# Weighted values of an attention kernel: the four diagonal key blocks in one go, in three packed slots, and a plan with other durations

## The chip, the cores and the metric

The kernel runs on one core of a Trainium2 chip. The metric is the device time of one execution in microseconds (us); lower is better. The kernel before took 1519.29 us, the median of three runs (1517.33 to 1524.02). All profiles are of one execution. Engines are named as in the profile: PE is TensorE's matmuls, PEld its weight loads, DVE VectorE, ACT ScalarE, POOL GpSimd, SP SyncE.

## What is computed

Two transformer layers on x of shape (4, 1024, 256), float32, 16 heads of 16. In each layer an attention and a feed-forward part read the same normalised rows, and both are added to x. Cut to what matters here:

```python
def _L0_attn_ref(x, Wq, bq, Wk, bk, Wv, bv, Wo, bo):
    ...
    scores = jnp.einsum('bhqd,bhkd->bhqk', Q, K) / scale
    causal = jnp.tril(jnp.ones((S, S), dtype=bool))
    scores = jnp.where(causal, scores, jnp.float32(-jnp.inf))
    attn = jax.nn.softmax(scores, axis=-1)
    out = jnp.einsum('bhqk,bhkd->bhqd', attn, V)
    ...
def _L1_attn_ref(x, Wq, Wk, Wv, Wo):
    ...
    scores = scores * mask
    attn = jax.nn.softmax(scores / T ** 0.5, axis=-1)
    out = jnp.einsum('bhts,bshd->bthd', attn, v).reshape(B, T, H * Dh)
...
x = x + _L0_attn_ref(xn, ...) + _L0_ffn_ref(xn, ...)
xn = _layernorm(x, axis=-1)
x = x + _L1_attn_ref(xn, ...) + _L1_ffn_ref(xn, ...)
```

The first feed-forward part is a mixture of 32 small experts with the best two taken, the second a matmul with the signs of its weights.

## The kernel before

The work is cut into eight stages, one per batch element and layer (`STAGES`), and each stage's attention into four groups of four heads (`NG`, `GH`). Per group the steps are:

- **max**: TensorE multiplies queries and keys (L1211, with a mask by L1214 on the diagonal) into banks of `WB`, and VectorE takes the largest of each row (L1049). They are negated, split in three bf16 parts, transposed and sent by a DMA into the rows below the queries, so that the second product already has the maximum subtracted.
- **st**: TensorE multiplies keys by queries (L1236, mask L1239) into one of three banks of `ST`. A unit is at most 512 columns; a group has 38 units, over two halves of 512 queries. Half 0 has key blocks 0 to 3, all on the diagonal, with 512, 384, 256 and 128 columns that count; half 1 has four full blocks and then four on the diagonal with the same widths. That makes 12 blocks a group, numbered 0 to 11 (`PVS`).
- **exp**: ScalarE takes the exponential of a unit (L816) from `ST` into a slot of `PT`. There are three slots (`PT_SLOTS`), each of one key block for four heads, used in turn.
- **pv**: TensorE multiplies the slot by the values (L1258) into `O`, four heads beside each other at `tile_position` (0, 32 j), each in its own 32 columns of the array. The operands are float32, so each matmul has two passes in the profile. A **go** of values is what stands without other work between: before, two blocks, (0, 1), (2, 3) and so on, six gos a group.
- **ocopy**, **out**: after the last block of a half ScalarE copies `O` (L825), TensorE transposes the copy (L1266), VectorE divides by the row sums.

Between these stand the steps of the next stage (its projections of queries and keys `qk`, feed-forward parts `hU`, `gT`, `ffn`) and the maxima of later groups. The order on every engine comes from a planner, `plan()`, which is run when the program is built: each step has a duration (`cost`), a due time and the steps it waits for, and `run_plan` lists the steps by them. Each engine then runs its list in that order; semaphores hold it where data or room is missing. The lines that the change touches are the durations in `plan()`, `exponentials` and `weighted_values`. In the kernel before, the slot of a block and the wait for it are

```python
q = (k * NG + g) * NPV + v
if u == PV_FIRST[v] and q >= PT_SLOTS:
    act.wait_ge(*pv_done.upto(0, q - PT_SLOTS + 1))
```

so block v waits for the values of the block three before it, and the go on TensorE waits for the exponentials of its second block.

Of the kernel before, what the change touches and what calls it, by code (L numbers as in the profile page):

```python
# [8 lines left out]
ACT = mybir.ActivationFunctionType  # L9
AX = mybir.AxisListType  # L10

P = 128
# [61 lines left out]

def chunk(c):
    return c % 2, c // 4, c // 2 % 2
# [20 lines left out]
def plan():  # L97
# [27 lines left out]
    for k, (b, l) in enumerate(STAGES):  # L125
# [11 lines left out]
        for i in range(4):  # L137
            src = [("sp", ("load", k))] if l == 0 else [("dve", ("wo", old, i))]
            job("dve", ("stats", k, i), 850, at(0.01 * i), src)
# [5 lines left out]
        for i in range(4):  # L145
            prev = [("pe", ("xT", k, i - 2))] if i >= 2 else []

            gone = []
            if k:
                gone = [("pe", ("v", k - 1, 3)), ("pe", ("qk", k - 1, NW - 1)), ("pe", ("ffn", k - 1, 3))]  # L150
                gone += [("pe", ("hU", k - 1, NT - 1)), ("pe", ("router", k - 1))] if STAGES[k - 1][1] == 0 else []
            if old >= 0:
                prev = prev + [("dve", ("wo", old, 3))]
            job("dve", ("norm", k, i), 820, at(0.05 + 0.01 * i), [("dve", ("root", k))] + prev)
            job("pe", ("xT", k, i), 460, at(0.05 + 0.01 * i), [("dve", ("norm", k, i))] + gone, PE_LAG)
            job("act", ("xT", k, i), ac(512), at(0.05 + 0.01 * i), [("pe", ("xT", k, i))])
# [3 lines left out]
        for c in range(NW):  # L160
# [6 lines left out]
            if (k, c) in ROTATED:  # L167
                i = ROTATED.index((k, c))
                used = [("pool", ("rope",) + ROTATED[i - 1])] if i else [("dve", ("qk", 0, NW // 2 - 1))]
                job("act", ("swap", k, c, 0), 690, due, [("pe", ("qk", k, c))] + used)  # L170
                job("act", ("swap", k, c, 1), 690, due, [("pe", ("qk", k, c))] + used)
                job("act", ("qk", k, c), 690, due, [("act", ("swap", k, c, i)) for i in range(2)] + slot)
                job("pool", ("rope", k, c), 3850, due, [done])
                done = ("pool", ("rope", k, c))
            else:
                job(done[0], done[1], 3100 if l == 0 else ac(512), due, [("pe", ("qk", k, c))] + slot)
# [14 lines left out]
        if l == 0:  # L191
# [5 lines left out]
            for j, cost in enumerate((3400, 2400, 3150)):  # L197
                job("dve", ("moe", k, j), cost, at(0.24 + 0.03 * j), [done] + held)
                done = ("dve", ("moe", k, j))
            job("act", ("moe", k), 500, at(0.3), [done])  # L200
            job("dve", ("moe", k, 3), 4500, at(0.33), [("act", ("moe", k)), ("dve", ("gate",))])
# [29 lines left out]
        for g in range(NG):  # L231
            gs = t0 + g * tg
            turn = (k, g - 1) if g else ((k - 1, NG - 1) if k else None)
            for i, (seg, qb, j, n, wd, diag) in enumerate(MAXU):
# [21 lines left out]
            for u, (half, kb, j, n, w) in enumerate(EXPU):  # L256
# [12 lines left out]
                if u == PV_FIRST[v]:  # L269
                    o = (k * NG + g) * NPV + v - PT_SLOTS  # L270
                    free = [("pe", ("pv", o // NPV // NG, o // NPV % NG, o % NPV | 1))] if o >= 0 else []
                free += [("act", ("exp", o // NEX // NG, o // NEX % NG, o % NEX)) for o in last_u]
                job("act", ("exp", k, g, u), ac(n * w), due, [("pe", ("st", k, g, u))] + free)

            for v in range(1, NPV, 2):
                half, kb = PVS[v]
                due = gs + tg * PV_LAST[v] / NEX - 500
                cost = 250 + sum(4 * (BANK - max(j - 4 * half, 0) * P) / 2.4 for j in (kb - 1, kb))
                free = []
                if kb == 1 and m + half >= 1:  # L280
                    o = m + half - 1
                    free = [("act", ("ocopy", o // 2 // NG, o // 2 % NG, o % 2))]
                if k or g or v > 1:
                    o = (k * NG + g) * NPV + v - 2
                    free.append(("pe", ("pv", o // NPV // NG, o // NPV % NG, o % NPV)))
                job("pe", ("pv", k, g, v), cost, due, [("act", ("exp", k, g, PV_LAST[v]))] + free
                    + ([(emptier(("v", k)), ("v", k, i)) for i in range(4)] if g == 0 and v == 1 else []), PE_LAG)
            for t in range(2):
# [6 lines left out]
                job("dve", ("out", k, g, t), 1250 + 1000 * l, due, [("pe", ("out", k, g, t))] + gone  # L295
# [103 lines left out]
def build(nc, a, out):  # L399
    ctx = ExitStack()  # L400
    with ctx:
# [302 lines left out]
        def _(act):  # L704
# [102 lines left out]
            def exponentials(k, g, u):  # L807
# [293 lines left out]
        def _(pe):  # L1101
# [140 lines left out]
            def weighted_values(k, g, last):  # L1242
                half = PVS[last][0]
                pe.wait_ge(*exp_done.upto(k, g * NEX + PV_LAST[last] + 1))
                if PVS[last][1] == 1:
# [4 lines left out]
                if g == 0 and last == 1:  # L1250
# [87 lines left out]
```

## Time and profile before

| what | before |
|---|---|
| median of 3 runs (lowest to highest) | 1519.29 us (1517.33 to 1524.02) |
| the profiled execution, its own time | 1520.53 us |
| its span, first to last instruction | 1518.4 us |
| mean granted TensorE clock in it | 0.984 |
| instructions | 27171 |

The profiled execution's time is 2.1 us over its span, which lies ahead of the first and behind the last instruction, and 1.2 us over the median. A row of a group names line, engine, operation, output and inputs, the count, then busy time and the mean duration of one; durations of matmuls overlap, so what a matmul costs is read from the distance of starts.

### The profile page before, as it was taken

Reading aid. Unit: us, or ns where it says so; the run is one execution under the profiler, and the core shown is the slowest. Engines: PE = TensorE matmul, PEld = TensorE weight load, DVE = VectorE, ACT = ScalarE, POOL = GpSimd, SP = SyncE. Lnnn points to the kernel's source line nnn. Section 1 sums busy time; section 2 is a strip of 40 time slices with the busy share of each in tenths; the row PEclk is TensorE's granted clock in tenths of the full one; section 3 lists DMA queues with packets and bytes.
Section 4 is the critical chain, followed back from the end, with each engine's and each line's share of the span. In section 5 each row is a group of like instructions: output and inputs, shape, how many; then the busy total and the mean of one; then the engine's idle time right before and its main releaser. Section 6 shows DMA issues by size and latency. Waiting matters only on the chain.

```text
span 1518.4 us, 27171 instructions
## 1 busy us (share of the span) xinstructions
PE 1450.5 (96%) x10398; PEld 814.2 (54%) x10398; DVE 1066.4 (70%) x2434; ACT 916.9 (60%) x1761; POOL 336.6 (22%) x303
## 2 busy tenths in 40 slices
PE   6799999999999999998999989999999999999997
PEld 4365455655457554654555645556554655457444
DVE  6957865778686778578667687477777678785851
ACT  3546656466665756566565565754757576664674
POOL 5333333030202202125140053500302130201000
PEclk9699999999999999999999999999999999999999
DMA  7221030300303030410300502103030300303000
GB/s 216 56 53 33 2 84 2 73 14 2 85 4 82 2 85 2 99 43 1 85 2 5 137 1 53 33 2 84 2 85 2 84 2 2 85 14 100 2 2 28
DMA packets 44096, 66.29 MB, mean 44 GB/s; under 512 B 7328, under 2 KB 18880, under 8 KB 43968
## 3 DMA queue, kind: packets, MB, share of 16 engines
q1 hardware_dynamic: 43968, 64.56, 17.8%
q8 instruction: 83, 1.36, 0.4%
q14 instruction: 45, 0.37, 0.1%
HBM read 9.23 MB, written 4.19 MB: 9 GB/s over the span
## 4 chain that ended last, share of the span: by engine, by line
PE 83%; DVE 9%; ACT 5%; issue 2%; POOL 1%; DMA 0%; ACTq 0%; DVEq 0%
PE WB L1111 25%; PE O L1258 16%; PE WB L1211 16%; PE ST L1236 14%; PE ST L1239 4%; PE WB L1214 3%; ACT PT L816 3%; DVE mxa L1049 2%; PE WB L1266 2%; DVE suffix L983 1%; PE WB L1136 1%; PE WB L1177 1%; DVE mxb L1049 1%; PE WB L1274 1%; DVE attn L1083 1%
## 5 line engine op out<-in xcount | busy, mean ns | idle before, releaser
L816 ACT ACTIVATE PT<-ST 128x512 f32<-128x512 f32 (+1 forms) x1216 | 625.0, 581 | 269.1 <-PE ST L1239 218.7
L1049 DVE TENSOR_REDUCE mxa<-WB 128x1 f32<-128x512 f32 (+3 forms) x864 | 528.4, 663 | 155.3 <-PE WB L1214 99.8
L1236 PE MATMUL ST<-QS,KS 99*128 99x512 bf16 (+3 forms) x1536 | 432.8, 329 | 18.8 <-ACT PT L816 14.2
L1211 PE MATMUL WB<-KS,QS 96*128 96x512 bf16 (+3 forms) x1536 | 432.1, 332 | 8.7 <-ACT proj L732 3.7
L1258 PE MATMUL O<-PT,Vaug 128*17 128x512 f32 (+3 forms) x3072 | 285.0, 489 | 4.7 <-ACT PT L816 4.0
L1049 DVE TENSOR_REDUCE mxb<-WB 128x1 f32<-128x384 f32 (+3 forms) x352 | 212.9, 635 | 48.1 <-PE WB L1214 47.6
L1236 PEld LDWEIGHTS ST<-QS,KS 99*128 99x128 bf16 x1536 | 146.7, 98 | 171.8 <-ACT PT L816 65.5
L1211 PEld LDWEIGHTS WB<-KS,QS 96*128 96x128 bf16 x1536 | 146.8, 98 | 145.7 <-DVE mxa L1049 31.5
L1214 PE MATMUL WB<-negmask,identb 128*128 128x128 bf16 x1024 | 198.9, 221 | 0.0
L1239 PE MATMUL ST<-negmaskT,identb 128*128 128x128 bf16 x1024 | 198.0, 220 | 0.0
L1258 PEld LDWEIGHTS O<-PT,Vaug 128*17 128x17 f32 x3072 | 70.4, 96 | 155.7 <-issue 102.4
L1214 PEld LDWEIGHTS WB<-negmask,identb 128*128 128x128 bf16 x1024 | 101.1, 99 | 32.3 <-issue 7.3
L665 POOL TENSOR_TENSOR proj<-proj,parts 128x512 f32<-128x512 f32 x60 | 69.2, 1157 | 216.8 <-ACT parts L782 216.8
L1239 PEld LDWEIGHTS ST<-negmaskT,identb 128*128 128x128 bf16 x1024 | 100.6, 98 | 28.3 <-issue 1.5
L647 POOL TENSOR_TENSOR x<-x,brow 128x512 f32<-128x512 f32 x32 | 42.1, 1314 | 311.5 <-DVE xn L932 311.5
L672 POOL TENSOR_TENSOR parts<-proj,parts 128x512 bf16<-128x512 f32 x60 | 69.5, 1162 | 49.3 <-ACT parts L787 49.3
L694 POOL TENSOR_TENSOR ev<-later_v,e_all 128x544 f32<-128x544 f32 x16 | 17.8, 1111 | 267.5 <-DVE attn L1083 219.8
L1111 PE MATMUL WB<-xT,w_k 128*128 128x512 f32 x128 | 65.5, 636 | 9.3 <-DVE Vaug L1041 8.8
L1111 PE MATMUL WB<-xT,w_q 128*128 128x512 f32 x128 | 62.1, 608 | 2.3 <-DVE mxa L1049 1.2
L1111 PE MATMUL WB<-w_u,xT 128*128 128x512 f32 x128 | 61.7, 607 | 0.0
L1111 PE MATMUL WB<-w_v,ghT 128*128 128x256 f32 x256 | 61.7, 384 | 0.0
L1111 PE MATMUL WB<-w_o,xn 128*128 128x256 f32 x256 | 60.6, 385 | 0.1
(148 smaller groups left out, 1440.0 us busy)
## 6 DMA issues: line engine op xcount, KB each, us to landing
QS<-parts SPq DMA_DIRECT2D x96, 256.0 KB, 4.5
KS<-parts SPq DMA_DIRECT2D x96, 256.0 KB, 4.6
x<-in_x SPq DMA_DIRECT2D x4, 1024.0 KB, 5.6
out<-x SPq DMA_DIRECT2D x8, 512.0 KB, 3.0
QS<-nmT SPq DMA_DIRECT2D x32, 24.0 KB
w_q<-in_w_q SPq DMA_DIRECT2D x2, 256.0 KB, 6.0
w_k<-in_w_k SPq DMA_DIRECT2D x2, 256.0 KB, 6.0
cos<-in_cos SPq DMA_DIRECT2D x1, 512.0 KB, 5.4
```

The costliest lines, as they stand in the source:

```text
L647: pool.tensor_tensor(xs, xs, row, ALU.add).then_inc(biased.sem, 1)
L665: pool.tensor_tensor(unit_slot(k, c), unit_slot(k, c), parts[:, 0, kind, hf * BANK:(hf + 1) * BANK], ALU.subtract).then_inc(rest1.sem, 1)
L672: pool.tensor_tensor(parts[:, 2, kind, tok], unit_slot(k, c), parts[:, 1, kind, tok], ALU.subtract).then_inc(part3.sem, 1)
L816: act.activation(PT[:, q % PT_SLOTS, j:j + n, 0:wd], src, ACT.Exp, scale=float(SCALE[STAGES[k][1]])).then_inc(exp_done.sem, 1)
L1049: dve.tensor_reduce(dst, bank, AX.X, ALU.max).then_inc(emptied, 1)
L1111: mm = pe.matmul(dst, lhsT, rhs, start=(i == 0), stop=(i == len(pairs) - 1))
L1211: mm = pe.matmul(bank[:, q * wd:(q + 1) * wd], QS[0:KR, h + qb * P:h + (qb + 1) * P], KS[0:KR, h + seg * BANK:h + seg * BANK + wd], start= ...
L1214: mm = pe.matmul(bank[:, (q + 1) * wd - P:(q + 1) * wd], identb[:, :], negmask[:, :], start=False, stop=True)
L1236: mm = pe.matmul(ST[:, o + i * wd:o + (i + 1) * wd], KS[0:KM, h + kb * P:h + (kb + 1) * P], QS[0:KM, h + q0:h + q0 + wd], start=True, stop ...
L1239: mm = pe.matmul(ST[:, o + i * wd:o + i * wd + P], identb[:, :], negmaskT[:, :], start=False, stop=True)
L1258: mm = pe.matmul(O[32 * j:32 * j + VA, BANK - cols:BANK], Vaug[:, kb, h * VA:(h + 1) * VA], PT[:, slot, j, 0:cols], start=(kb == 0), stop= ...
L1266: mm = pe.transpose(bank[:, n * P:(n + 1) * P], OT[:, t, n * P:(n + 1) * P], ident[:, :])
```

## The change

The gos become (0, 1, 2, 3), (4, 5), (6, 7) and (8, 9, 10, 11): four a group. The four blocks of a diagonal take three slots: the 128 columns of the fourth stand behind the 384 of the second (`BANK - P` columns into its slot). A group takes ten slots in place of twelve. A slot is free when the whole go that last used it is done. And the durations by which the planner sets the order are other ones. The diff, cut to its core:

```diff
+GOES = [(0, 1, 2, 3), (4, 5), (6, 7), (8, 9, 10, 11)]
+GO_OF = {v: go for go in GOES for v in go}
+SEAT, NSEAT = {}, 0
+for go in GOES:
+    for i, v in enumerate(go[:3]):
+        SEAT[v] = (NSEAT + i, 0)
+    if len(go) == 4:
+        SEAT[go[3]] = (NSEAT + 1, BANK - P)
+    NSEAT += min(len(go), 3)
+GO_AT = {SEAT[v][0]: GO_OF[v] for v in range(NPV)}
+def go_before(k, g, place):
+    o = (k * NG + g) * NSEAT + place - PT_SLOTS
+    return None if o < 0 else (o // NSEAT // NG, o // NSEAT % NG, GO_AT[o % NSEAT][-1])
...
-            job("dve", ("stats", k, i), 850, at(0.01 * i), src)
+            job("dve", ("stats", k, i), 740, at(0.01 * i), src)
...
-            job("dve", ("norm", k, i), 820, at(0.05 + 0.01 * i), [("dve", ("root", k))] + prev)
+            job("dve", ("norm", k, i), 1080, at(0.05 + 0.01 * i), [("dve", ("root", k))] + prev)
...
-                job(done[0], done[1], 3100 if l == 0 else ac(512), due, [("pe", ("qk", k, c))] + slot)
+                job(done[0], done[1], 3020 if l == 0 else ac(512), due, [("pe", ("qk", k, c))] + slot)
...
-            for j, cost in enumerate((3400, 2400, 3150)):
+            for j, cost in enumerate((3000, 2400, 2600)):
...
-            job("dve", ("moe", k, 3), 4500, at(0.33), [("act", ("moe", k)), ("dve", ("gate",))])
+            job("dve", ("moe", k, 3), 3500, at(0.33), [("act", ("moe", k)), ("dve", ("gate",))])
...
-                job("dve", ("max", k, g, i), n * wd / 0.96 + 125, due, [("pe", ("max", k, g, i))]
-                    + ([("dve", ("split",) + before[1:])] if before else []))
+                job("dve", ("max", k, g, i), n * wd / 0.96 + 100, due, [("pe", ("max", k, g, i))]
+                    + ([("dve", ("split",) + before[1:])] if before else []), 90.0)
...
-            job("dve", ("split", k, g), 1400 + 750 * l, gs - 0.2 * tg, last + ([("act", before)] if before else [])
+            job("dve", ("split", k, g), 1200 + 250 * l, gs - 0.2 * tg, last + ([("act", before)] if before else [])
...
-                job("act", ("exp", k, g, u), ac(n * w), due, [("pe", ("st", k, g, u))] + free)
+                job("act", ("exp", k, g, u), ac(n * w) - 55, due, [("pe", ("st", k, g, u))] + free, 115.0)
-            for v in range(1, NPV, 2):
+            for go in GOES:
+                v = go[-1]
...
-                job("dve", ("out", k, g, t), 1250 + 1000 * l, due, [("pe", ("out", k, g, t))] + gone
+                job("dve", ("out", k, g, t), 950 + 1050 * l, due, [("pe", ("out", k, g, t))] + gone
...
-                if u == PV_FIRST[v] and q >= PT_SLOTS:
-                    act.wait_ge(*pv_done.upto(0, q - PT_SLOTS + 1))
+                place, behind = SEAT[v]
+                old = go_before(k, g, place)
+                if u == PV_FIRST[v] and old:
+                    act.wait_ge(*pv_done.upto(old[0], old[1] * NPV + old[2] + 1))
...
-                act.activation(PT[:, q % PT_SLOTS, j:j + n, 0:wd], src, ACT.Exp,
+                slot = ((k * NG + g) * NSEAT + place) % PT_SLOTS
+                act.activation(PT[:, slot, j:j + n, behind:behind + wd], src, ACT.Exp,
...
-                for v in (last - 1, last):
+                for v in go:
                     kb = PVS[v][1]
-                    slot = ((k * NG + g) * NPV + v) % PT_SLOTS
+                    place, behind = SEAT[v]
+                    slot = ((k * NG + g) * NSEAT + place) % PT_SLOTS
...
-                                       PT[:, slot, j, 0:cols], start=(kb == 0), stop=(kb == 4 * half + 3), tile_position=(0, 32 * j))
+                                       PT[:, slot, j, behind:behind + cols], start=(kb == 0), stop=(kb == 4 * half + 3), tile_position=(0, 32 * j))
```

In the planner a step exp that opens a slot now waits for the go given by `go_before`, and a step pv for the exponentials of the go's last block. Further down in the program all lines move by 18 to 23; L816 becomes L837, L1211 L1232, L1236 L1257, L1258 L1281.

How the order moves is shown at two places. The first is TensorE's list in the last stage, second group of heads, blocks 8 to 11 (`KS,QS` into `WB` are maxima of a later group, into `ST` score units; a row is one matmul or, with x4, four equal ones, and the two passes are not told apart). Before, the go of blocks 8 and 9 with what stands around it:

```order
L1211 MATMUL WB<-KS,QS 128x128
L1214 MATMUL WB<-negmask,identb 128x128
L1258 MATMUL O<-PT,Vaug 17x512 x4
L1258 MATMUL O<-PT,Vaug 17x384 x4
L1211 MATMUL WB<-KS,QS 128x512 x2
L1236 MATMUL ST<-QS,KS 128x128
```

and further down the go of blocks 10 and 11:

```order
L1211 MATMUL WB<-KS,QS 128x256
L1214 MATMUL WB<-negmask,identb 128x128
L1258 MATMUL O<-PT,Vaug 17x256 x4
L1258 MATMUL O<-PT,Vaug 17x128 x4
L1236 MATMUL ST<-QS,KS 128x512
```

With the change, the only go of that diagonal, up to the next score unit:

```order
L1257 MATMUL ST<-QS,KS 128x512
L1260 MATMUL ST<-negmaskT,identb 128x128
L1281 MATMUL O<-PT,Vaug 17x512 x4
L1281 MATMUL O<-PT,Vaug 17x384 x4
L1281 MATMUL O<-PT,Vaug 17x256 x4
L1281 MATMUL O<-PT,Vaug 17x128 x4
L1232 MATMUL WB<-KS,QS 128x512
L1232 MATMUL WB<-KS,QS 128x256
L1235 MATMUL WB<-negmask,identb 128x128
```

```order
L1232 MATMUL WB<-KS,QS 128x256
L1235 MATMUL WB<-negmask,identb 128x128
L1289 MATMUL WB<-ident,OT 128x128 x4
L1257 MATMUL ST<-QS,KS 128x512
L1260 MATMUL ST<-negmaskT,identb 128x128
```

The values of blocks 8 and 9 have moved behind the last score unit of the group and two of the next group, together with those of 10 and 11. Between the two pieces of the change stand two more maxima of 256 columns with their masks.

The second place is ScalarE's list at the end of the same group, with the semaphores that each row waits for (`pv_done` is the values' signal, `st_full` a score unit's). Before:

```order
L816 ACTIVATE PT<-ST 128x384 [waits pv_done,st_full]
L816 ACTIVATE PT<-ST 128x384 [waits st_full] x3
L816 ACTIVATE PT<-ST 128x2x256 [waits pv_done,st_full]
L816 ACTIVATE PT<-ST 128x2x256 [waits st_full]
L816 ACTIVATE PT<-ST 128x4x128 [waits pv_done,st_full]
L816 ACTIVATE PT<-ST 128x512 [waits pv_done,st_full]
L825 ACTIVATE OT<-O 128x512 [waits bank_full,pv_done]
L816 ACTIVATE PT<-ST 128x512 [waits st_full] x3
```

With the change:

```order
L837 ACTIVATE PT<-ST 128x384 [waits pv_done,st_full]
L837 ACTIVATE PT<-ST 128x384 [waits st_full] x3
L837 ACTIVATE PT<-ST 128x2x256 [waits pv_done,st_full]
L837 ACTIVATE PT<-ST 128x2x256 [waits st_full]
L837 ACTIVATE PT<-ST 128x4x128 [waits pv_done,st_full]
L846 ACTIVATE OT<-O 128x512 [waits bank_full,pv_done]
L837 ACTIVATE PT<-ST 128x512 [waits pv_done,st_full]
```

The copy of `O` has moved ahead of the next group's first exponential, and both wait for the diagonal's go.

## Rows read from the trace of the kernel before

**Rows 1.** The page, parts 1 and 4: busy time; the chain by engine and line.

```profile
PE 1450.5 (96%) x10398; PEld 814.2 (54%) x10398; DVE 1066.4 (70%) x2434; ACT 916.9 (60%) x1761; POOL 336.6 (22%) x303
...
PE 83%; DVE 9%; ACT 5%; issue 2%; POOL 1%; DMA 0%; ACTq 0%; DVEq 0%
PE WB L1111 25%; PE O L1258 16%; PE WB L1211 16%; PE ST L1236 14%; PE ST L1239 4%; PE WB L1214 3%; ACT PT L816 3%; DVE mxa L1049 2%; PE WB L1266 2%; DVE suffix L983 1%; PE WB L1136 1%; PE WB L1177 1%; DVE mxb L1049 1%; PE WB L1274 1%; DVE attn L1083 1%
```

**Rows 2.** Table of stretches: window and length, busy time per engine, granted clock, DMA.

```profile
0.00:100.00 100.00, 76.49 (x301) 43.46 (x302) 75.21 (x173) 43.62 (x60) 40.46 (x48) 0.86 0.37 104
...
700.00:800.00 100.00, 95.66 (x627) 50.61 (x627) 71.38 (x160) 59.62 (x113) 36.49 (x30) 0.97 0.15 33
...
1200.00:1300.00 100.00, 99.23 (x723) 58.22 (x726) 73.30 (x179) 63.87 (x127) 22.41 (x21) 1.00 0.19 42
```

**Rows 3.** The page, part 5: the groups of the values' matmuls.

```profile
L1258 PE MATMUL O<-PT,Vaug 128*17 128x512 f32 (+3 forms) x3072 | 285.0, 489 | 4.7 <-ACT PT L816 4.0
```

**Rows 4.** Timeline of PE around one go: start, length, line, shapes, count.

```profile
581.18 0.38 PE L1236 MATMUL ST<-QS,KS 99*128 99x512 bf16 x1
581.40 0.22 PE L1239 MATMUL ST<-negmaskT,identb 128*128 128x128 bf16 x1
581.46 0.38 PE L1211 MATMUL WB<-KS,QS 96*128 96x512 bf16 x1
...
581.77 0.62 PE L1258 MATMUL O<-PT,Vaug 128*17 128x512 f32 x4
...
582.21 0.61 PE L1258 MATMUL O<-PT,Vaug 128*17 128x512 f32 x4
...
582.64 0.61 PE L1258 MATMUL O<-PT,Vaug 128*17 128x512 f32 x4
...
583.07 0.61 PE L1258 MATMUL O<-PT,Vaug 128*17 128x512 f32 x4
...
583.61 0.48 PE L1111 MATMUL WB<-w_f,xT 128*128 128x256 f32 x1
```

**Rows 5.** Waits of PE, 110 to 1440 us: total, times, longest; fourteen rows.

```profile
PE ST L1236 <- ACT PT L816: 13.3, 21, 1.8
PE WB L1211 <- ACT proj L732: 3.7, 5, 1.1
PE O L1258 <- ACT PT L816: 3.1, 10, 0.5
...
PE WB L1274 <- DVE attn L1083: 0.2, 1, 0.2
```

**Rows 6.** Last stage, second group, blocks 8 to 11: ACT timeline; stretch 1443.5 to 1449.

```profile
1441.88 2.82 ACT L816 ACTIVATE PT<-ST 128x384 f32<-128x384 f32 x6
1447.21 1.31 ACT L816 ACTIVATE PT<-ST 128x512 f32<-128x512 f32 x2 [2.50 <-PE ST L1239]
...
1443.50:1449.00 5.50, 5.50 (x65) 2.85 (x63) 4.92 (x10) 2.40 (x5) 0.00 (x0) 1.00 0.01 3
```

**Rows 7.** Timeline of the last group's end: ACT, then PE.

```profile
1499.54 2.24 ACT L816 ACTIVATE PT<-ST 128x384 f32<-128x384 f32 x5 [1.04 <-PE ST L1239]
1503.21 0.60 ACT L816 ACTIVATE PT<-ST 128x512 f32<-128x512 f32 x1 [1.44 <-PE ST L1239]
...
1500.91 1.70 PE L1258 MATMUL O<-PT,Vaug 128*17 128x512 f32 x16
1502.54 0.23 PE L1236 MATMUL ST<-QS,KS 99*128 99x128 bf16 x1
...
1503.86 0.84 PE L1258 MATMUL O<-PT,Vaug 128*17 128x256 f32 x16 [0.69 <-ACT PT L816]
```

More of the change, by code:

```diff
@@ L268, in plan @@
                 free = []
-                if u == PV_FIRST[v]:
-                    o = (k * NG + g) * NPV + v - PT_SLOTS
-                    free = [("pe", ("pv", o // NPV // NG, o // NPV % NG, o % NPV | 1))] if o >= 0 else []
+                old = go_before(k, g, SEAT[v][0])
+                if u == PV_FIRST[v] and old:
+                    free = [("pe", ("pv",) + old)]
                 free += [("act", ("exp", o // NEX // NG, o // NEX % NG, o % NEX)) for o in last_u]
-                job("act", ("exp", k, g, u), ac(n * w), due, [("pe", ("st", k, g, u))] + free)
-            for v in range(1, NPV, 2):
+                job("act", ("exp", k, g, u), ac(n * w) - 55, due, [("pe", ("st", k, g, u))] + free, 115.0)
+            for go in GOES:
+                v = go[-1]
                 half, kb = PVS[v]
                 due = gs + tg * PV_LAST[v] / NEX - 500
-                cost = 250 + sum(4 * (BANK - max(j - 4 * half, 0) * P) / 2.4 for j in (kb - 1, kb))
+                cost = 250 + sum(4 * (BANK - max(PVS[i][1] - 4 * half, 0) * P) / 2.4 for i in go)
                 free = []
-                if kb == 1 and m + half >= 1:
+                if PVS[go[0]][1] == 0 and m + half >= 1:
                     o = m + half - 1
                     free = [("act", ("ocopy", o // 2 // NG, o // 2 % NG, o % 2))]
-                if k or g or v > 1:
-                    o = (k * NG + g) * NPV + v - 2
-                    free.append(("pe", ("pv", o // NPV // NG, o // NPV % NG, o % NPV)))
+                if k or g or go[0]:
+                    o = (k * NG + g) * len(GOES) + GOES.index(go) - 1
+                    free.append(("pe", ("pv", o // len(GOES) // NG, o // len(GOES) % NG, GOES[o % len(GOES)][-1])))
                 job("pe", ("pv", k, g, v), cost, due, [("act", ("exp", k, g, PV_LAST[v]))] + free
-                    + ([(emptier(("v", k)), ("v", k, i)) for i in range(4)] if g == 0 and v == 1 else []), PE_LAG)
+                    + ([(emptier(("v", k)), ("v", k, i)) for i in range(4)] if g == 0 and go[0] == 0 else []), PE_LAG)
             for t in range(2):
@@ L812, in exponentials @@
                 q = (k * NG + g) * NPV + v
-                if u == PV_FIRST[v] and q >= PT_SLOTS:
-                    act.wait_ge(*pv_done.upto(0, q - PT_SLOTS + 1))
+                place, behind = SEAT[v]
+                old = go_before(k, g, place)
+                if u == PV_FIRST[v] and old:
+                    act.wait_ge(*pv_done.upto(old[0], old[1] * NPV + old[2] + 1))
                 src = ST[:, s % ST_BANKS * BANK:s % ST_BANKS * BANK + n * wd].rearrange("p (h q) -> p h q", h=n)
-                act.activation(PT[:, q % PT_SLOTS, j:j + n, 0:wd], src, ACT.Exp,
+                slot = ((k * NG + g) * NSEAT + place) % PT_SLOTS
+                act.activation(PT[:, slot, j:j + n, behind:behind + wd], src, ACT.Exp,
                                scale=float(SCALE[STAGES[k][1]])).then_inc(exp_done.sem, 1)
@@ L1244, in weighted_values @@
                 pe.wait_ge(*exp_done.upto(k, g * NEX + PV_LAST[last] + 1))
-                if PVS[last][1] == 1:
+                go = GO_OF[last]
+                if PVS[go[0]][1] == 0:
                     if k or g or half:
@@ L1249, in weighted_values @@
                         pe.wait_ge(o_zero, 1)
-                if g == 0 and last == 1:
+                if g == 0 and go[0] == 0:
                     pe.wait_ge(*empty(("v", k, 3)))
-                for v in (last - 1, last):
+                for v in go:
                     kb = PVS[v][1]
-                    slot = ((k * NG + g) * NPV + v) % PT_SLOTS
+                    place, behind = SEAT[v]
+                    slot = ((k * NG + g) * NSEAT + place) % PT_SLOTS
                     cols = BANK - max(kb - 4 * half, 0) * P
```

## Prediction

> **What bounds the kernel now.** I read the page first. TensorE is busy for 1450.5 of 1518.4 us, and the chain of work that ended last lies on it for 83% of the span, VectorE and ScalarE for 9% and 5% [rows 1]. The table of stretches says where that holds: up to 100 us the kernel fills up (TensorE busy 76.49 of 100), from there on 95 to 99 of every 100, for instance 95.66 from 700 to 800 us and 99.23 from 1200 to 1300 us [rows 2]. So time taken off TensorE's queue comes off the end nearly whole, and ScalarE and VectorE matter only where TensorE waits for them. In the waits of the long middle (110 to 1440 us) TensorE has fourteen rows, together 29.5 us, and the largest, 13.3 us, is a score unit that waits for the exponentials to empty its bank; the values wait for exponentials 3.1 us [rows 5].
>
> The line that the change touches is the weighted values, L1258: 3072 matmuls (32 head groups, 12 key blocks, 4 heads, two passes each), 285.0 us busy [rows 3]. One group has 4608 columns over its 12 blocks; the four heads stream beside each other, a column takes four cycles at 2.4 GHz, so 32 x 4608 x 4 / 2.4 GHz = 245.8 us are streaming. The other 39.2 us, over 192 gos, are 0.204 us for each go.
>
> **The price of one go**, from one go of two full blocks [rows 4]. The reader should look at starts. Ahead of the go, a full-width bf16 matmul is followed after 0.22 us (581.18 to 581.40); the last before the go is followed after 0.31 us (581.46 to 581.77): 0.09 us to enter. Inside, the passes start 0.44, 0.43 and 0.43 us apart, and the step from the first block to the second (582.21 to 582.64) is no longer than a step inside a block. The last pass is followed after 0.54 us (583.07 to 583.61): 0.11 us to leave. With the 0.01 of the first pass, a go costs 0.21 us beyond its streaming, and a boundary between two blocks of one go costs nothing. That agrees with the 0.204 of the group.
>
> The Trainium skill, TensorEngine Tiling (Array Packing), section Tiling Modes (Key Properties), says that a change of tiling mode drains TensorE; the values sit in four 32-column tiles, what stands around them uses the whole array. TensorE: Matmul & The Clock Gate, section Step-by-step: what each phase is for, gives the drain some 128 cycles: an estimate from that figure is 53 ns each way, 0.107 us a go, and with it the sum below would be 6.8 us instead of 13.4. The rows show twice that price, and I go by the rows.
>
> **The change part by part.**
>
> *Fewer gos.* Six a group become four: in 32 groups 64 gos fall away, and their streaming stays. 64 x 0.21 = **13.4 us off TensorE's queue**. Bounds: 64 x 0.11 = 7.0 us, if only leaving were saved; 64 x 0.22 = 14.1 us, by the upper rounding of the starts. I take 13.4. No matmul, weight load or signal is added or removed; two semaphore waits of TensorE a group go.
>
> *The wait that is added.* The go of a diagonal comes after the exponentials of its fourth block, and all three slots are then full. The next block's first exponential waits for the whole go: streaming 1280 x 4 / 2.4 GHz = 2.13 us and, from its start on, 0.12 of edges: 2.25 us. Queued behind it on ScalarE are all later steps (the copy of O stands just ahead of it and waits for the same go); who waits is the fourth score unit on, since three banks of scores are filled ahead. Before, there was the same kind of hold: a 128-column block, fourth of its half, waited for a go of its first two blocks, twice a group. The rows have one at full length: ScalarE sat idle for 2.50 us until 1447.21, around the go of blocks 8 and 9, while TensorE was busy 5.50 of 5.50 us, since maxima of later groups filled its queue [rows 6]. The order of the change has that cover too: behind the same group's diagonal go stand three units of maxima (five matmuls and four masks) and the transposed output ahead of the next score unit. I cost this wait at **nothing**. If the cover were gone, each diagonal go would cost what the very last go of the kernel cost, where no maxima are left: 0.69 us [rows 7].
>
> *The end.* Without maxima the last group is a chain. Before: blocks 8 and 9 from 1500.91, the last score unit at 1502.54, its exponential at 1503.21 for 0.60 us, the last go at 1503.86, over 0.76 us later (384 columns, 0.64, and 0.12) [rows 7]. Now the score unit stands ahead of the values. The exponentials before it end at 1501.78 (1499.54 + 2.24), so its exponential ends at 1502.4, the go starts at about 1502.45 and takes 2.25 us: 1504.7 against 1504.62. Moved work, the same end: **0**, between -1.4 (the ScalarE gap of 1.44 us closes with nothing in its place) and +1.5 us (the 1.49 us that blocks 8 and 9 stream are added bare).
>
> *Planned durations.* They remove and add no work; they change which filler stands where, on all queues. What can be won is at most TensorE's 29.5 us of waits; as much can be lost. The order stays of the same kind: 614 score units stand alone between other work before and after, and the maxima run as far ahead (some 58 units at the first score unit of a group). The run of 38 maxima at the start keeps its place. I take **0**, with -10 and +10 us (a third of the waits) as ends. The transfers of q, k and the negated maxima are issued in the same number and hang on the same steps. Packing a 128-column block behind a 384-column one changes an address alone.
>
> *Clock.* The granted clock was 0.97 from 700 to 800 us, with TensorE at its least busy of the middle, and 1.00 from 1200 to 1300 us [rows 2]. So 3 us of that stretch are what the lower level (1.2 GHz) cost; other gaps in the queue could bring or save as much. It stays inside the ends above.
>
> **Sum.** The profiled execution took 1520.53 us: 1520.5 - 13.4 = 1507.1. The median of the runs, 1519.29, lies 1.2 us lower, so I say **1506 us** beside that median. What this kernel's measurement can tell from no change is about 0.5%, 7.6 us.
>
> **Rivals.**
>
> 1. *The saving is given back* (0.18): TensorE arrives 0.21 us earlier at places where it waits for ScalarE or VectorE anyway, or the price of a go belongs to something other than its edges. For it: 29.5 us of waits exist, and from 700 to 800 us TensorE is busy for 95.66 only [rows 2, 5]. Against: they are spread over fourteen kinds, mostly below a microsecond, and the price shows at the edges alone [rows 4]. Time: 1519 us.
>
> 2. *A better order* (0.12): planned durations closer to the real ones let a third of the waits go, 10 us. For it: the largest row is scores that wait for exponentials, which such a plan places [rows 5]. Against: score units stand between other work no more often than before. Time: 1506 - 10 = 1496 us.
>
> 3. *TensorE starves at the diagonals* (0.10), the slower side: the hold of 2.25 us outlasts the filler, so TensorE waits at its own go for the last exponential and behind it for the first of the next. Price: 0.69 us where nothing covers it [rows 7]. If half of the 64 diagonal gos are bare, 32 x 0.69 = 22 us: 1506 + 22 = 1528 us. It decides from a mean of 0.21 us a diagonal go on, where it eats the saving, and shows as slower from 0.33 us (13.4 + 7.6 over 64). Against it: the 2.50 us hold that cost TensorE nothing [rows 6], and 3.1 us of such waits in all of the middle [rows 5]. The Trainium skill, Perfetto Trace Analysis, section Optimization Strategy, says that the same gap repeating on the engine that should be saturated can mean too few buffers; three slots all taken by one go are such a case. By that rule a gap would stand at every diagonal go; the trace so far has it on ScalarE, not on TensorE.
>
> That the change does not do what it says can be left out: the order has 128 gos, 64 of them with four blocks.
>
> **How the numbers follow.** My forecast (0.60) has 1506 us, with its own range from 1500 to 1512 (7.0 to 14.1 saved, the end within 1.5 us, some of the order's bound). The range takes in the better order and most of the give-back: 1496 to 1520 us. Faster by over 0.5%: nearly all of the forecast and the better order, 0.72. Within 0.5%: 0.18. Slower: 0.10.
>
> **What would show it.** Right: the group of the values keeps 3072 matmuls and falls from 285.0 to about 285.0 - 13.4 = 272 us busy; a diagonal go stands in the timeline as one piece of 32 matmuls with steps of 0.43 us or the same by columns; TensorE's busy time falls to about 1437 us and its waits in the middle stay near 29.5 us, the waits of ScalarE's exponentials may grow. Wrong in the way of rival 1: busy falls by 13 us, the span doesn't. Rival 3: the rows in which scores or values wait for exponentials grow by 13 us or more. Wrong at the root: the values stay at 285 us.

## The result, and the profile after

The change took 1524.12 us, the median of 20 runs (1522.75 to 1533.07), beside 1520.8 us of the kernel before (20 runs, 1516.4 to 1524.43): a ratio of 1.0031, with 95% between 1.0022 and 1.004. It is 3 us longer where 13 us less were forecast. The profiled execution spans 1521.7 us at a mean granted clock of 0.982. Lines of the change stand 18 to 23 further down than before.

The page of the change, parts 1 and 4 (before: [rows 1]):

```profile
PE 1447.1 (95%) x10398; PEld 823.4 (54%) x10398; DVE 1057.0 (69%) x2434; ACT 910.1 (60%) x1761; POOL 337.0 (22%) x303
...
PE 80%; DVE 10%; ACT 5%; DMA 2%; issue 2%; SPq 0%; POOL 0%; ACTq 0%; DVEq 0%
```

Part 5 of the same page, the values (before: [rows 3]):

```profile
L1281 PE MATMUL O<-PT,Vaug 128*17 128x512 f32 (+3 forms) x3072 | 279.3, 497 | 4.1 <-ACT PT L837 3.8
```

TensorE's busy time fell by 3.4 us, the values' by 5.7, while the span grew: time between the instructions has come in. The timeline of TensorE around one diagonal go shows that the edges did fall away:

```profile
523.10 0.33 PE L1232 MATMUL WB<-KS,QS 96*128 96x384 bf16 x1
523.26 0.22 PE L1235 MATMUL WB<-negmask,identb 128*128 128x128 bf16 x1
523.41 2.35 PE L1281 MATMUL O<-PT,Vaug 128*17 128x512 f32 x32
525.69 0.61 PE L1232 MATMUL WB<-KS,QS 96*128 96x512 bf16 x2
```

From start to start the go takes 2.28 us, 0.15 over the 2.13 us of its 1280 columns, and the mask ahead of it 0.15 instead of the 0.06 us that it takes elsewhere [rows 4]: one pair of edges where there were two.

TensorE's waits from 110 to 1440 us, the largest of fourteen rows (before: [rows 5]):

```profile
PE ST L1257 <- ACT PT L837: 11.8, 23, 1.4
PE WB L1232 <- DVE attn L1104: 7.4, 5, 2.3
PE O L1281 <- ACT PT L837: 2.8, 5, 1.2
PE WB L1132 <- DVE mxa L1070: 2.6, 1, 2.6
PE WB L1241 <- DVE nmp L1086: 2.5, 4, 1.5
PE WB L1232 <- DVE mxb L1070: 2.4, 1, 2.4
```

In the kernel before, the waits for `attn` at the maxima were

```profile
PE WB L1211 <- DVE attn L1083: 1.9, 1, 1.9
```

The waits for ScalarE are no longer than before (16.9 us in all fourteen rows, 21.1 before); those for VectorE have grown from 8.4 to 18.7 us. The table of stretches (window and length, busy time of PE, PEld, DVE, ACT, POOL, granted clock, DMA) shows where they lie; 700 to 800 us was at 95.66 before [rows 2]:

```profile
600.00:700.00 100.00, 95.92 (x707) 57.91 (x709) 64.76 (x165) 60.64 (x120) 23.23 (x22) 0.97 0.21 54
700.00:800.00 100.00, 93.14 (x606) 48.96 (x599) 71.50 (x150) 58.35 (x111) 39.34 (x33) 0.97 0.14 33
900.00:1000.00 100.00, 92.61 (x589) 48.82 (x588) 66.25 (x131) 62.76 (x118) 43.56 (x36) 0.98 0.14 33
```

The same view of the kernel before, 900 to 1000 us:

```profile
900.00:1000.00 100.00, 95.03 (x643) 50.39 (x639) 65.28 (x134) 63.58 (x120) 39.47 (x33) 1.00 0.14 33
```

**An account from the starts.** A row of waits leaves out gaps of some tenths of a microsecond, since the durations of matmuls overlap. So I took all starts of TensorE's 10398 matmuls in a trace; what lies between two starts beyond the first one's columns at 2.4 GHz is booked as an edge of a go (up to 0.115 us leaving, 0.096 entering), as loss at the lower clock where the granted clock is at 1.2 GHz, and as wait if over 0.045 us is left. Another order of booking moves a row by some 1 us, and each column is one execution. In us, over the whole span:

| | before | change | e1 | e2 | e3 | e4 | s4_pairs | s4_gos | s4_gos_old | f1 | f2 |
|---|---|---|---|---|---|---|---|---|---|---|---|
| edges of gos | 37.3 | 24.7 | 24.8 | 37.2 | 24.7 | 24.7 | 37.3 | 24.7 | 24.6 | 24.7 | 24.9 |
| waits | 103.4 | 117.7 | 111.8 | 100.9 | 114.6 | 119.5 | 99.7 | 112.4 | 109.8 | 115.9 | 116.6 |
| of these for VectorE | 32.1 | 46.5 | 32.7 | 40.6 | 33.2 | 47.5 | 28.4 | 43.8 | 30.4 | 46.1 | 34.4 |
| of these for ScalarE | 50.3 | 45.9 | 53.1 | 36.3 | 57.1 | 46.9 | 49.2 | 44.7 | 55.4 | 45.7 | 57.6 |
| lost at 1.2 GHz | 18.3 | 20.4 | 30.5 | 26.8 | 23.2 | 23.8 | 22.3 | 33.9 | 30.7 | 25.8 | 28.6 |

The change: 12.6 us less at the edges, 14.3 us more waits, 2.1 us more at the lower clock, together +3.8; the spans differ by 3.3.

One part of the waits for VectorE follows the gos through all kernels: maxima that wait for VectorE to empty a bank of `WB`. It is 7 to 12 us in the five kernels with pairs (11 before, 12 in e2), 14 to 16 us in the four planned kernels with the big gos and VectorE's old durations, and 23 to 26 us in the five with its new ones (23 in the change).

### The profile page after: what moved, and what is told of

It is laid out like the page before. It is cut to its first block, busy times and chain, and to the rows that moved or that the text cites. A ratio compares the mean times of both kernels' runs of the same rounds, so it can differ in the third digit from the quotient of the medians.

```text
span 1521.7 us, 27170 instructions
## 1 busy us (share of the span) xinstructions
PE 1447.1 (95%) x10398; PEld 823.4 (54%) x10398; DVE 1057.0 (69%) x2434; ACT 910.1 (60%) x1761; POOL 337.0 (22%) x303
## 4 chain that ended last, share of the span: by engine, by line
PE 80%; DVE 10%; ACT 5%; DMA 2%; issue 2%; SPq 0%; POOL 0%; ACTq 0%; DVEq 0%
PE WB L1132 24%; PE O L1281 16%; PE WB L1232 15%; PE ST L1257 13%; ACT PT L837 4%; PE WB L1235 3%; PE ST L1260 3%; DVE mxa L1070 2%; PE WB L1289 1%; DMA QS<-parts 1%; DVE attn L1104 1%; DVE mxb L1070 1%; DVE suffix L1004 1%; PE WB L1157 1%; PE WB L1297 1%
## 5 line engine op out<-in xcount | busy, mean ns | idle before, releaser
L837 ACT ACTIVATE PT<-ST 128x512 f32<-128x512 f32 (+1 forms) x1216 | 621.5, 583 | 166.1 <-PE ST L1260 116.7
L1257 PE MATMUL ST<-QS,KS 99*128 99x512 bf16 (+3 forms) x1536 | 433.3, 328 | 16.4 <-ACT PT L837 12.2
L1232 PE MATMUL WB<-KS,QS 96*128 96x512 bf16 (+3 forms) x1536 | 432.3, 331 | 15.7 <-DVE attn L1104 7.4
L1281 PE MATMUL O<-PT,Vaug 128*17 128x512 f32 (+3 forms) x3072 | 279.3, 497 | 4.1 <-ACT PT L837 3.8
L1070 DVE TENSOR_REDUCE mxb<-WB 128x1 f32<-128x384 f32 (+3 forms) x352 | 209.7, 635 | 40.0 <-PE WB L1235 39.7
L1257 PEld LDWEIGHTS ST<-QS,KS 99*128 99x128 bf16 x1536 | 147.3, 98 | 154.6 <-ACT PT L837 62.2
L1232 PEld LDWEIGHTS WB<-KS,QS 96*128 96x128 bf16 x1536 | 146.5, 98 | 136.5 <-DVE mxa L1070 27.6
L1281 PEld LDWEIGHTS O<-PT,Vaug 128*17 128x17 f32 x3072 | 77.7, 98 | 166.5 <-issue 129.4
L846 ACT ACTIVATE OT<-O 128x512 f32<-128x512 f32 x64 | 38.1, 596 | 152.7 <-PE O L1281 152.6
L674 POOL TENSOR_TENSOR rope_b<-rope_b,sin 128x512 f32<-128x512 f32 x28 | 36.0, 1287 | 137.9 <-ACT proj L750 137.9
```

Of the source, the lines that this page charges most:

```text
L837: act.activation(PT[:, slot, j:j + n, behind:behind + wd], src, ACT.Exp, scale=float(SCALE[STAGES[k][1]])).then_inc(exp_done.sem, 1)
L846: act.activation(OT[:, t, :], O[:, :], ACT.Copy).then_inc(o_copied.sem, 1)
L1070: dve.tensor_reduce(dst, bank, AX.X, ALU.max).then_inc(emptied, 1)
L1232: mm = pe.matmul(bank[:, q * wd:(q + 1) * wd], QS[0:KR, h + qb * P:h + (qb + 1) * P], KS[0:KR, h + seg * BANK:h + seg * BANK + wd], start= ...
L1257: mm = pe.matmul(ST[:, o + i * wd:o + (i + 1) * wd], KS[0:KM, h + kb * P:h + (kb + 1) * P], QS[0:KM, h + q0:h + q0 + wd], start=True, stop ...
```

## The experiments

All ratios are to runs of the kernel before on the same chip, with 95% intervals. A theory's letter holds for its own group of runs; B means one thing in the group with a1_pairs_extra, and from m0_slots4 on another, the burst.

**Durations or gos?** e1 and e2 take one half of the change each, e3 and e4 split its durations. Against the change:

```diff
e1, e4: -  job("act", ("exp", k, g, u), ac(n * w) - 55, ..., 115.0)
        +  job("act", ("exp", k, g, u), ac(n * w), ...)
e1, e3: -  the new durations of VectorE's steps and of qk
        +  those of before
e2:     -  GOES of four, SEAT, go_before
        +  the pairs of before, all new durations
```

> The four gos and packed slots, with all durations of the plan as before. Theory D (the durations spoil the order: VectorE's steps are planned shorter, and TensorE waits for banks that VectorE empties): the 12.6 us that the edges of 64 gos cost less stay, so a ratio to before of 0.991 to 0.994 (about 1508 to 1512 us). Theory G (the diagonal go itself gives it back, since ScalarE and VectorE get nothing to do for 2.25 us): ratio 1.000 to 1.005. Theory S (any new order lands a per cent to either side): anything, and no agreement between this run and the next three.

> The gos of two and twelve slots as before, with all new durations. Theory D: slower than before by what the change lost, ratio 1.008 to 1.014 (about 15 us of waits on VectorE). Theory G: ratio 0.997 to 1.003, waits of TensorE on VectorE as before (32 us). Theory S: anything.

> The four gos, the new duration and lag of the exponentials alone, VectorE's durations as before. Theory D with VectorE's durations to blame: as with all old durations, ratio 0.991 to 0.995. Theory D with the exponentials to blame: ratio 1.002 to 1.005, as the change. Theory G: 1.000 to 1.005.

> The four gos, VectorE's new durations alone, the exponentials' as before. Theory D with VectorE to blame: ratio 1.002 to 1.005 and waits of TensorE on VectorE near the 46 us of the change. With the exponentials to blame: 0.991 to 0.995. Theory G: 1.000 to 1.005.

Measured: e1 1.0038 [1.0026, 1.0051], e2 1.0024 [1.0012, 1.0035], e3 1.0021 [1.001, 1.0031], e4 1.0039 [1.0025, 1.0053]. Theory G's ranges hold all four ratios (though not the 32 us of waits for VectorE that it gave e2: 40.6); theory D's fail at e1 and e2. Every kernel with the big gos saves its 12.6 us and none is faster; the durations decide only whether TensorE then waits more for VectorE (with VectorE's new ones: e4 and the change) or for ScalarE (with VectorE's old ones: e1 and e3, e1 also at the lower clock). The durations alone, without any go changed, cost 0.24% (in e2's column at the lower clock, 26.8 against 18.3 us, not in waits). So they are not what ate the saving, though an order can move the time by some 4 us by itself.

**A fourth slot, and TensorE with more to do.** s3_gos makes room (layer 1 uses the k, v and o weights of layer 0, the sine table is the cosine's, four loads fewer) and changes nothing else; s4_gos and s4_pairs use the room for a fourth slot and are planned anew, s4_gos with the durations of the change, s4_pairs with those of before; a1_pairs_extra is before with 256 more matmuls of 128 columns:

```diff
s3, s4:  -  "q1", "k1", "v1", "o1", "f1")}        +  "q1", "f1")}; w["k1"] = w["k0"] and so on; sin = cos
s4:      -  PT_SLOTS = 3                           +  PT_SLOTS = 4
a1:      +  if diag and (j + q) % 4 == 1:
         +      pe.matmul(bank[:, (q + 1) * wd - P:(q + 1) * wd], identb, identb, start=True, stop=True)
```

> Makes room: three weights of the second layer and the sine table are left out (the first layer's weights and the cosine stand in for them, so the output is another one, and four loads at the start fall away). Four gos, three slots, order as in the change. A control for the next run: all theories expect the change's time, ratio 1.001 to 1.005, a little less if the loads at the start matter.

> As the control, with the same values left out, but four slots, so that ScalarE can fill the next block while a diagonal go runs; planned anew with four. Theory H (the hold of ScalarE during the diagonal go gives the saving back): 10 to 14 us faster than the control, ratio 0.991 to 0.996. Theory B (TensorE is not what bounds the stretches where a stage's next projections are made, so shorter gos only wait longer): within 4 us of the control.

> Gos of two as before with the same values left out and four slots. Theory H: the pairs had such a hold too, but a shorter one, so 0 to 5 us faster than before, and the four-slot kernel with four gos is 8 to 13 us faster than this one. Theory B: ratio 0.997 to 1.002, and no more than 4 us between the two kernels with four slots.

> The kernel before, its order unchanged, with 256 more matmuls of 128 columns (one for each eighth maxima piece, overwritten by the piece itself): 256 x 0.056 = 14.3 us more work for TensorE, spread over all groups. If TensorE bounds throughout (theory H, and my prediction): ratio 1.008 to 1.011. Theory B (a good part of TensorE's time is slack): 1.002 to 1.006.

Measured: s3_gos 1.0032 [1.0019, 1.0044], the change again; s4_gos 1.0061 [1.0047, 1.0075]; s4_pairs 0.9999 [0.9989, 1.001]; a1_pairs_extra 1.0078 [1.0064, 1.0093], 11.8 us for 14.3 us of work, so 0.83 passes through (0.7 to 1.0 by the interval); the ratio lies just under theory H's range. Work added to TensorE does come out at the end: TensorE bounds the kernel on the whole. That the fourth slot did not help spoke against the hold, but s4_gos, 0.3% behind its control, also lost 15.6 us more than before at the lower clock, so it settles nothing.

**The edit alone, in an order that stands still.** m0_old lets the planner make before's order, then puts the first go of each diagonal where the second stood; m1_new does it in e2's order.

```diff
+ORDER = run_plan(plan())[0]        # with the pairs
+ORDER["pe"] = [s for s in ORDER["pe"] if s[0] != "pv" or s[3] not in (1, 9)]
```

> The kernel before with its own order of jobs on every engine; only the two goes of each diagonal are put together, where the second of them stood, in the three packed slots. Nothing is planned anew. Theory P (the saving at the edges is real, and the order that the planner makes anew around the bigger go gives it back in waits): 12.6 us less at the edges of the passes, of which 0.83 reaches the end as in a1_pairs_extra, so 10.5 us: ratio 0.991 to 0.995. Theory G (the diagonal go itself gives it back, whatever the order: ScalarE is held until the go ends, its ST banks stay full, the two pv goes no longer fill a gap each): ratio 1.000 to 1.005, with the waits of TensorE 10 us or more above those of before.

> The same edit in the order of e2_pairs_new_plan, that is the order which the planner makes for pairs under the newly read durations. Theory P: about 10 us below e2_pairs_new_plan (1.0024), a ratio of 0.993 to 0.998. Theory G: 1.002 to 1.007.

Measured: m0_old 1.0315 [1.0295, 1.0335], m1_new 1.0285 [1.0264, 1.0306]. Theory P falls outright, and theory G had the sign but not the size: in an order that fits the pairs, the edit costs 48 us, and it is the planner that brings most of that back. ScalarE's longest waits in m0_old (total, times, longest):

```profile
ACT PT L873 <- PE ST L1296: 152.2, 142, 4.2
ACT PT L873 <- PE O L1317: 125.7, 44, 4.1
```

Before has no row in which the exponentials wait for `O`. The next exponential now waits for the whole diagonal go everywhere; at 44 of the 64 diagonals it stands first in ScalarE's list there, at the others the copy of `O` does.

**Hold or burst?** A hold of ScalarE, or the two gos' work standing in one place. m0_slots4 is m0_old with a fourth slot (room as in s3_gos): no hold. h0_hold is the kernel before with two waits one pair later: hold without anything merged. m0_fine waits for the values of the block that frees the slot, not for the whole go. m0_second merges the second half's diagonals only.

```diff
m0_slots4: +  PT_SLOTS = 4                     # after the order is made
h0_hold:   -  act.wait_ge(*pv_done.upto(0, q - PT_SLOTS + 1))
           +  act.wait_ge(*pv_done.upto(0, q - PT_SLOTS + 1 + 2 * (v in (0, 4))))
m0_fine:   -  old = go_before(k, g, place)
           +  old = pass_before(k, g, place)   # the last block in that slot
m0_second: +  GOES = [(0, 1), (2, 3), (4, 5), (6, 7), (8, 9, 10, 11)]
```

What the expectations call key block 4 of a second half is block 4 of the group, the first of its second half.

> m0_old with four slots instead of three (the room comes from sin = cos and from layer 1 using layer 0's k, v and o weights, 4 loads fewer, so the output is different; the same room left s3_gos and s4_pairs within 0.2% of their partners). No exp waits later than in before: the one behind a diagonal has a slot of its own. Theory H (the hold of ScalarE at the diagonal is what costs): ScalarE's waits on O, 125.7 us in m0_old, go to under 15 us and the ratio to 0.990 to 0.996. Theory B (the burst: eight goes fewer to fill gaps with, whatever ScalarE does): ratio stays at 1.025 to 1.035.

> The kernel before, its pairs and its order, with two waits of ScalarE moved one pair later: the first exp of key block 4 of a second half, and of the next group's block 0, wait for the pass that ends the diagonal. Nothing is merged, no edge is saved. Theory H: the hold costs what m0_old cost plus the edges that m0_old saved, 48 + 10 = 58 us: ratio 1.030 to 1.042. Theory B: 1.000 to 1.006.

> m0_old, but the exp behind a diagonal waits for the pass that frees its own slot (that of the diagonal's first block, 512 of 1280 columns) and not for the whole go. Theory H: the hold is 60% shorter, so the 48 + 10 us of it fall to about 25 and the ratio is 1.005 to 1.018. Theory B: 1.025 to 1.035, as m0_old.

> m0_old with only the diagonal of the second half in one go, the first half's in two: half the goes saved, half the holds. If each hold costs the same, half of m0_old's: ratio 1.013 to 1.019. If the hold at a half's start (key block 4 behind the first diagonal) is the dear one, 1.000 to 1.008; if that at a group's end is, 1.02 to 1.03.

Measured: m0_slots4 1.0058 [1.004, 1.0076], h0_hold 1.0245 [1.0227, 1.0263], m0_fine 1.0094 [1.0075, 1.0112], m0_second 1.0093 [1.0072, 1.0113]. m0_slots4 and h0_hold lie between the two theories, m0_fine where theory H put it: both are real. m0_second lies between equal holds and a dear one at a half's start, nearer to the latter: the second half's diagonals cost 14 of the 48 us, so those of the first half, behind which key block 4 is held, are the dearer ones. The hold alone costs 37 us; without it the merged gos still lose 9 us although the edges save 12.6. These kernels have before's order, so TensorE's 7326 other matmuls are the same one by one, and the lag behind before can be booked by place. In us of the traces:

| grown by | m0_slots4 | m0_fine | m0_swap | m0_old | h0_hold |
|---|---|---|---|---|---|
| the diagonal's gos themselves | -9.1 | -9.7 | -9.1 | -10.4 | -1.6 |
| from the emptied place to the go | +23.5 | +24.5 | +20.5 | +20.3 | +0.4 |
| from behind the go to the next go | -10.7 | -4.2 | +17.5 | +33.1 | +33.1 |
| elsewhere | +1.8 | +1.5 | +4.4 | +5.5 | +6.1 |
| together | +5.5 | +12.1 | +33.3 | +48.5 | +38.0 |

*The burst* is row two. TensorE before, around the go that is taken out in the third stage, second group, and the same matmuls of m0_slots4:

```profile
523.66 0.83 PE L1258 MATMUL O<-PT,Vaug 128*17 128x384 f32 x8
524.42 0.34 PE L1211 MATMUL WB<-KS,QS 96*128 96x384 bf16 x1
...
525.10 0.38 PE L1211 MATMUL WB<-KS,QS 96*128 96x512 bf16 x1
525.32 0.22 PE L1236 MATMUL ST<-QS,KS 99*128 99x128 bf16 x1
```

```profile
529.41 0.33 PE L1269 MATMUL WB<-KS,QS 96*128 96x384 bf16 x1
...
530.24 0.34 PE L1269 MATMUL WB<-KS,QS 96*128 96x384 bf16 x1 [0.20 <-DVE mxa L1107]
530.42 0.22 PE L1272 MATMUL WB<-negmask,identb 128*128 128x128 bf16 x1
530.71 0.39 PE L1269 MATMUL WB<-KS,QS 96*128 96x512 bf16 x1
530.93 0.22 PE L1294 MATMUL ST<-QS,KS 99*128 99x128 bf16 x1
```

0.68 us from the first of these maxima to the 512-column one before, 1.30 now. VectorE reads the maxima from the `WB` banks back to back:

```profile
528.91 1.27 DVE L1107 TENSOR_REDUCE mxa<-WB 128x1 f32<-128x512 f32 x2
530.11 1.94 DVE L1107 TENSOR_REDUCE mxb<-WB 128x1 f32<-128x384 f32 x4
```

The go that stood here, 1.63 us from start to start, had given VectorE the time to empty the banks. Without it TensorE runs up against VectorE's pace. Over the whole span, maxima wait for VectorE 26 to 29 us in m0_old, m0_slots4, m0_fine and m0_swap, against 11 before and 8 in h0_hold, where no go has left its place.

*The hold* is row three. ScalarE at the same diagonal in h0_hold, and before:

```profile
539.58 1.09 ACT L816 ACTIVATE PT<-ST 128x512 f32<-128x512 f32 x2 [1.36 <-PE O L1258]
540.55 0.60 ACT L825 ACTIVATE OT<-O 128x512 f32<-128x512 f32 x1
```

```profile
527.88 0.60 ACT L825 ACTIVATE OT<-O 128x512 f32<-128x512 f32 x1 [0.32 <-PE O L1258]
528.72 2.56 ACT L816 ACTIVATE PT<-ST 128x512 f32<-128x512 f32 x5 [0.25 <-PE ST L1236]
```

In ScalarE's list the exponentials stand ahead of the copy of O in both kernels; now that they are held, the copy comes behind them, and TensorE of h0_hold, which takes its list in order, waits for that copy:

```profile
539.95 0.67 PE L1236 MATMUL ST<-QS,KS 99*128 99x512 bf16 x2
541.30 0.63 PE L1266 MATMUL WB<-ident,OT 128*128 128x128 f32 x4 [0.68 <-ACT OT L825]
```

**By which way?** m0_swap is m0_old with the copy of O ahead of the held exponential at those 44 places.

```diff
+act.remove(copy); act.insert(act.index(held), copy)
```

> m0_old with one thing moved: at the 44 diagonals where ScalarE's list had the held exp ahead of the copy of O (both wait for the same go), the copy now stands ahead of that exp. Theory R (the hold costs through the copy behind it: the transposes on TensorE, L1266 of before, wait for OT, 19.0 us in h0_hold against 0.9 in before, and VectorE's maxima pile up behind them): most of the hold's price goes, a ratio of 1.006 to 1.014. Theory X (it costs through the exps that come late, whichever stands first): 1.025 to 1.033.

Measured: 1.0253 [1.0238, 1.0267], the lower end of theory X's range. The way over the copy is worth some 9 us of 48 (15 between the two traces). With it closed, the exponentials come later by the copy's 0.60 us, and TensorE waits for them instead: behind the gos, the distances from one start to the next grow by 15.6 us at score units (8.5 in m0_old) and by next to nothing at the transposes (22.7 in m0_old).

**Does a shorter hold help the planned order?** f1_fine and f2_fine_old are the change and e1 with m0_fine's waits, known to the planner; s4_gos_old is e1 with four slots.

```diff
f1, f2:  -  ... else 0.0)
         +  ... else EARLY.get((key, a), 0.0))   # streaming of the passes behind the one that frees the slot
s4_gos_old: PT_SLOTS = 4, durations of before
```

> The change, but an exp waits for the pass that frees its slot and not for the whole go, and the planner reckons with that; durations as in the change. Theory H (in the change's own order, too, the hold is what gives the saving back): 6 to 12 us below the change, a ratio to before of 0.995 to 0.999. Theory B (the burst is what is left: one place for what two goes did, which no earlier release gives back): 1.001 to 1.005, and ScalarE's waits on O shrink all the same.

> As f1_fine, but planned with the durations of before. Theory H: 0.995 to 0.999, against 1.0038 of e1_gos_old_plan. Theory B: 1.001 to 1.006.

> Four slots, goes of four, planned with before's durations (room as in s4_gos, so the output is different). No hold at all. Theory H: 0.990 to 0.996. Theory B: 1.000 to 1.005, with TensorE's waits 10 us or more above before's.

Measured: f1_fine 1.0056 [1.0038, 1.0074], f2_fine_old 1.006 [1.0041, 1.0078], s4_gos_old 1.0027 [1.0013, 1.0041]. Neither a shorter hold nor none makes a planned order of these gos faster than before. Of ScalarE's waits in the change the largest is now the copy's, which the planner has put ahead of the held exponential at every diagonal:

```profile
ACT OT L846 <- PE O L1281: 152.6, 58, 4.6
ACT PT L837 <- PE ST L1260: 116.7, 103, 4.7
```

In m0_slots4, where nothing is held, the same row has 114.1 us, so by itself it does not show a hold:

```profile
ACT OT L883 <- PE O L1318: 114.1, 62, 6.5
```

The lists do: copy and exponential wait for the same go, at which ScalarE stands still at 58 of 64 diagonals. That costs TensorE little, since its waits for ScalarE have not grown (45.9 us, 50.3 before). No version of the study beats the kernel before; s4_pairs, the nearest, equals it.

## Why the prediction was wrong

- **The price of a go: right.** 64 gos fewer took 12.6 us off the edges (0.197 us each; 13.4 and 0.21 predicted). The Trainium skill, TensorEngine Tiling (Array Packing), section Tiling Modes (Key Properties), says that a change of tiling mode drains TensorE; the runs agree that a change costs time. The prediction's estimate of 0.107 us a go, from the Trainium skill, TensorE: Matmul & The Clock Gate, section Step-by-step: what each phase is for, is little more than half of what the runs show. The sign that the prediction named for it, a busy time of 272 us, was badly chosen: the row has 279.3, since durations of one go overlap and the edges hardly count in them.
- **"Time taken off TensorE's queue comes off the end nearly whole": the step that failed.** It holds for work as such (0.83 in a1_pairs_extra), but not for a go that also fills a gap. The working priced the go's edges and left out what its place was worth: in before's order the emptied place costs 23.5 us, of which 10.7 come back behind the go. No term of the sum had that: the 13.4 us went into it whole.
- **"I cost this wait at nothing": true only of an order made for it.** In before's order the hold costs 37 us, 0.58 a diagonal, near the bound of 0.69 that the prediction had for a bare go. In the change's own order TensorE's score units wait for the exponentials 11.8 us (13.3 before) and its transposes 0.2 for the copy, so the cover stood, as the 2.50 us gap of [rows 6] let expect.
- **"I take 0" for the planned durations and the order, between -10 and +10: mis-sized.** The new order has 14.3 us more waits and 2.1 us more at the lower clock. The text looked for cover at the diagonals and at ScalarE; the time went to VectorE (32.1 to 46.5 us), and TensorE's busy share fell most in two stretches in which GpSimd has much to do (700 to 800 and 900 to 1000 us). VectorE's share is not the burst alone: 8.5 of its 14.4 us stand in e2 already, without any big go. Nearer to the burst are the maxima that wait for VectorE, 11 us more than in e2 (other waits for VectorE are 5 us less); but most of that is the row of `attn`, five waits where before had one, all five behind divisions that were held up as the last section shows. How much of the 14.3 us is the emptied place and how much is chance in the planner's list stays open: with VectorE's old durations the maxima's waits grow by 3 to 5 us only, and the rest stands in other rows.
- **The end: right, in part by luck.** From the last go of two full blocks to the last copy of `O` were 10.07 us (1494.70 to 1504.77), now 9.86. But before had 1.8 us of another step of TensorE inside this stretch, which the change has ahead of it; by an estimate from these rows the end without that help would be 1 to 2 us longer, about the prediction's upper bound of +1.5 us. TensorE's timeline before, then of the change, then ScalarE's of the change:

```profile
1497.34 1.94 PE L1111 MATMUL WB<-w_o,xn 128*128 128x256 f32 x8
```

```profile
1497.88 1.91 PE L1281 MATMUL O<-PT,Vaug 128*17 128x512 f32 x16
```

```profile
1507.74 0.60 ACT L846 ACTIVATE OT<-O 128x512 f32<-128x512 f32 x1 [2.47 <-PE O L1281]
```

- **The rivals.** Rival 1 (1519 us, 0.18) has the outcome: the edges' saving given back in waits. Its ground was the 0.21 us by which TensorE arrives earlier; in the fixed order it is the whole go that is missing, 1.63 us in the example. Rival 3 has the mechanism, TensorE starving around the diagonals, with a price of 0.58 us each where nothing is arranged for it, and it should have been worked out for the emptied place as well as for the hold. The Trainium skill, Perfetto Trace Analysis, section Optimization Strategy, has a repeated gap as a sign of too few buffers; in before's order the runs agree (a fourth slot takes 1.0315 to 1.0058), in the planned one they don't (1.0027 against 1.0038, intervals that overlap).

## What to carry to other kernels

An instruction on the bounding engine has two values, its length and the time that it gives the others; before merging two into one, look at what the engine does in the place that becomes empty, and whether who empties its banks keeps up there. A planner that is run again hides the price of such an edit in other rows: hold the order still, make the edit alone, then add or remove one wait at a time. And price a new wait on a helper engine by what is queued behind it there, not by the wait.

## What the runs showed of the hardware

A VectorE instruction with both inputs in SBUF can be held up while GpSimd works. The view of the tile `attn` in the change (min, median, max ns) has the same operation with one input in PSUM and with both in SBUF:

```profile
L1104 DVE TENSOR_TENSOR attn<-WB,rec x128: 212/214/226, 126.2 to 1206.6; 128x64 f32<-128x64 f32 x128
L1104 DVE TENSOR_TENSOR attn<-num,rec x128: 209/218/1285, 495.3 to 1510.5; 128x64 f32<-128x64 f32 x128
```

In the timeline of the change four of the second kind took 2.22 us beside two additions of GpSimd:

```profile
567.26 2.26 POOL L690 TENSOR_TENSOR parts<-proj,parts 128x512 bf16<-128x512 f32 x2
...
567.65 2.22 DVE L1104 TENSOR_TENSOR attn<-num,rec 128x64 f32<-128x64 f32 x4
```

The Trainium skill, SBUF — State Buffer, section Who interferes with whom, says that a VectorE instruction with two SBUF inputs contends with a GpSimd instruction that reads SBUF; the maxima of 1285 and 226 ns agree. All five of TensorE's waits for `attn` at the maxima, 7.4 us, end behind such divisions of 0.6 to 1.3 us (before: one, 1.9 us), and no duration in the plan knows of them.
